# First node pass of a two-layer graph network: other stage lags and orders, and three products of four on GpSimd

**Trace summary.** One profiled execution on the slowest core, in us unless ns is written; L12 is line 12 of the kernel. 1 busy time (PEld: TensorE's weight loads), 2 busy tenths in 40 slices (PEclk: granted clock), 3 DMA queues, 4 the chain that ended last, 5 costly groups with the idle time before them and its releaser, 6 DMA issues. The chain is left out here.

```text
span 7472.2 us, 138716 instructions
## 1 busy us (share of the span) xinstructions
PE 5888.2 (79%) x33864; PEld 4312.4 (58%) x33864; DVE 6147.2 (82%) x19726; ACT 3479.9 (47%) x8144; POOL 5020.3 (67%) x5696
## 2 busy tenths in 40 slices
PE   7777777776777777767777767777599999999999
PEld 3566666665766666654444333434366666666666
DVE  8777777776988888877777777777799999999998
ACT  0355555555333333324333333333366666666665
POOL 0366666666777777766777777777466666666665
PEclk9899999998999999986666665656799999999999
DMA  6255555554333333321111111211122222222221
GB/s 287 84 167 168 168 167 166 165 168 146 86 86 89 92 92 92 92 78 45 48 49 50 52 51 52 53 52 50 50 75 73 72 72 72 74 74 72 72 72 61
DMA packets 613027, 697.00 MB, mean 93 GB/s; under 512 B 181024, under 2 KB 384967, under 8 KB 609355
## 3 DMA queue, kind: packets, MB, share of 16 engines
q1 hardware_dynamic: 531402, 531.56, 22.2%
q0 software_dynamic: 81536, 164.42, 8.1%
HBM read 349.94 MB, written 361.29 MB: 95 GB/s over the span
## 5 line engine op out<-in xcount | busy, mean ns | idle before, releaser
L1157 POOL DMA_INDIRECT e_rows<-x,e_gidx x784 | 789.6, 1007 | 295.0 <-issue 210.7
L609 DVE TENSOR_TENSOR e_prod<-e_wide,e_ps_aggs 128x2048 f32<-128x2048 f32 x392 | 877.9, 2281 | 25.3 <-ACT e_ps_aggs L566 23.8
L655 PE MATMUL e_ps_sum<-ident,e_prod 128*128 128x128 f32 x6272 | 783.8, 279 | 117.8 <-DVE e_prod L609 94.1
L1786 PEld LDWEIGHTS n_ps_y<-n_w,n_hidden 128*128 128x128 f32 x6272 | 776.4, 191 | 141.1 <-issue 95.6
L1786 PE MATMUL n_ps_y<-n_w,n_hidden 128*128 128x128 f32 x6272 | 846.1, 281 | 0.0
L655 PEld LDWEIGHTS e_ps_sum<-ident,e_prod 128*128 128x128 f32 x6272 | 707.1, 144 | 183.5 <-DVE e_prod L609 182.8
L1781 PE MATMUL n_ps_hid<-n_x3T,n_w 128*128 128x512 f32 x1568 | 791.9, 607 | 0.2 <-ACT n_x3T L1569 0.2
L1515 POOL TENSOR_TENSOR n_scales<-n_spreads,n_half 128x8 f32<-128x8 f32 x196 | 320.6, 1636 | 662.5 <-DVE n_spreads L1683 662.5
L1587 ACT ACTIVATE n_normed<-n_rectified,n_shift,n_scales 128x128 f32<-128x128 f32 x784 | 323.0, 482 | 508.3 <-POOL n_shift L1517 508.3
L1178 POOL DMA_INDIRECT attended<-e_outrow,e_sidx x392 | 395.6, 1009 | 209.4 <-issue 92.0
L1575 ACT ACTIVATE n_hidden<-n_ps_hid,n_b 128x512 f32<-128x512 f32 x784 | 510.8, 675 | 51.0 <-PE n_ps_hid L1781 44.9
(11 more groups left out here) (276 smaller groups left out, 16913.1 us busy)
## 6 DMA issues: line engine op xcount, KB each, us to landing
attended<-pre_zeros SPq DMA_DIRECT2D x28, 1792.0 KB, 43.2
bases<-n_bases SPq DMA_DIRECT2D x196, 256.0 KB, 2.8
wide<-n_softmax SPq DMA_DIRECT2D x196, 256.0 KB, 3.1
x<-n_x SPq DMA_DIRECT2D x196, 256.0 KB, 2.9
wide<-n_x SPq DMA_DIRECT2D x196, 256.0 KB, 3.0
n_rows<-x SPq DMA_DIRECT2D x196, 256.0 KB, 2.6
n_attended<-attended SPq DMA_DIRECT2D x196, 256.0 KB, 2.9
n_rows<-in_x SPq DMA_DIRECT2D x195, 256.0 KB, 2.8
```

The lines of the kernel that those rows point to most:

```text
L609: v.tensor_tensor(prod[:, j, :, :].rearrange("p k (h d) -> p k h d", h=HEADS0), wide[:, slot, j, 0:HM].rearrange("p (h k o) -> p k h o", k ...
L655: last = pe.matmul(tile, prod[:, j, k, :], ident[:, :], start=False, stop=(k == MIX - 1), is_transpose=True)
L1157: pool.indirect_dma_start(rows[:, slot, k, :], None, dram["x1"], bass.IndirectOffsetOnAxis(ap=gidx[:, slot, k:k + 1], axis=0)).then_inc(s_ ...
L1786: last = pe.matmul(p_y[slot % 2][:, j, :], hidden[:, k, j * P:(j + 1) * P], w2[:, k, :], start=False, stop=(k == CH - 1 and j == TILES - 1))
```

**Old kernel.**

- median of 3 runs: 7476.37 us
- profiled execution, its own time: 7473.45 us
- its span in the trace: 7472.2 us
- busy in the whole span: TensorE, VectorE, ScalarE, GpSimd: 5888.2, 6147.2, 3479.9, 5020.3 us
- the stretch 400 to 1400 us, all node pass: TensorE, VectorE, ScalarE, GpSimd: 769.32, 718.18, 584.56, 656.43 us
- the same stretch: granted TensorE clock, DMA share: 0.93, 0.52

**Task.**

```python
h = jnp.maximum(_layernorm(x, axis=-1), 0.0)
# inside the layer, per node (HEADS = 8, BASES = 4, HEAD_D = 16):
bases = jnp.einsum('nc,bcd->nbd', h, bases_W).reshape(n, BASES * HEAD_D)
w = h @ comb_W + comb_b
w = jax.nn.softmax(w.reshape(n, HEADS, BASES * N_AGG), axis=-1)
...
# the self loop's share of z = einsum('nhba,nbad->nhd', w, aggs): weight times basis, summed over the 4 bases
x = x + z + bias
```

**Patch.** All five engines' stage lists and SyncE's list get other lags, and on three engines another order. The self loop's four products, weight times basis, were split two on VectorE and two on GpSimd; now VectorE does the first and GpSimd the other three. The arithmetic is the same.

```diff
--- before.py
+++ after.py
@@ -803,7 +803,7 @@
                 sp.dma_start(node_rows(dram["x1"], GN * GROUP, g)[0], x1[:, two, :, :]).then_inc(s_put_x[two], 16)
                 sp.dma_start(node_rows(dram["wide"], GN * GROUP, g)[0][:, :, HM:HM + C], x1[:, two, :, :]).then_inc(s_put_x[two], 16)
 
-            skewed(sp, GN, (load, 0), (put_bases, 5), (put_softmax, 6), (put_x, 8), peel=2, width=RING)
+            skewed(sp, GN, (load, 0), (put_bases, 6), (put_softmax, 7), (put_x, 9), peel=2, width=RING)
             for i in range(3):
                 sp.wait_ge(s_put_b[i], 16 * len(range(i, GN, 3)))
                 sp.wait_ge(s_put_w[i], 16 * len(range(i, GN, 3)))
@@ -850,11 +850,11 @@
             def products_last(g, slot, turn):
                 two, three = slot % 2, slot % 3
                 pool.wait_ge(s_wself, g + 1)
-                for b in (2, 3):
+                for b in (1, 2, 3):
                     last = product(pool, b, two, bases[:, three, :, BD + b * D0:BD + (b + 1) * D0])
                 last.then_inc(s_prod_last, 1)
 
-            skewed(pool, GN, (shifts, 1), (scaled_bases, 2), (softmaxes, 3), (residuals, 3), (products_last, 3), width=RING)
+            skewed(pool, GN, (shifts, 1), (products_last, 5), (scaled_bases, 4), (softmaxes, 4), (residuals, 4), width=RING)
 
         @block.scalar
         def _(act):
@@ -911,7 +911,7 @@
 
             act.preload_act_table_set("natural_log_exp_and_others")
             act.wait_ge(s_ready, 1)
-            skewed(act, GN, (exponents, 3), (normalise, 1), (finish, 5), (copy_bases, 2), (columns, 1), (totals, 4), (scales, 0), width=RING)
+            skewed(act, GN, (exponents, 4), (columns, 2), (normalise, 1), (finish, 6), (copy_bases, 3), (scales, 0), (totals, 5), width=RING)
 
         @block.vector
         def _(v):
@@ -974,7 +974,7 @@
                 v.wait_ge(s_bases, g + 1)
                 if after(g, 2):
                     v.wait_ge(s_summed, g - 1)
-                for b in (0, 1):
+                for b in (0,):
                     last = product(v, b, two, p_bases[two][:, :, b * D0:(b + 1) * D0])
                 last.then_inc(s_prod, 1)
 
@@ -988,7 +988,7 @@
                     v.wait_ge(s_exp, g)
                 v.tensor_tensor(by_head(lower[:, :, :]), by_head(p_mix[slot % 2][:, :, :]), spread(top[:, :], MIX), ALU.subtract).then_inc(s_sub, 1)
 
-            skewed(v, GN, (row_moments, 0), (weight_sums, 3), (self_weights, 3), (products, 3), (tops, 2), (shift_down, 2), width=RING)
+            skewed(v, GN, (row_moments, 0), (weight_sums, 4), (self_weights, 4), (products, 4), (tops, 3), (shift_down, 3), width=RING)
 
         @block.tensor
         def _(pe):
@@ -1039,7 +1039,7 @@
                         last = pe.matmul(tile, prod[:, two, b, j, :], ident[:, :], start=False, stop=(b == BASES - 1), is_transpose=True)
                 last.then_inc(s_summed, 1)
 
-            skewed(pe, GN, (project, 2), (rows_back, 5), (turns, 1), (total, 4), width=RING)
+            skewed(pe, GN, (turns, 2), (project, 3), (rows_back, 6), (total, 5), width=RING)
 
 
 def edges1(nc, shape, keep, dram, edge_attr, ln_g, ln_b, wts, biases, We):
```

**Predicted.** The prediction took a loop of short waits between engines to bound the node pass at 7.81 us a group; at 7.0 us, 196 x 0.81 = 159 us saved, 7476 - 159 = 7317 us, range 7235 to 7405.

**Outcome.** The kernel now needs 2.7% less time.

The changed kernel takes 7276.3 us, the median of 4 runs (7270.85 to 7278.0), against 7477.26 us before: a ratio of 0.973, 95% interval 0.9713 to 0.9747. That is 201 us less. The node pass, from the issue of its first load to that of its last x1 store, goes from 1553.7 us (263.9 to 1817.6) to 1342.8 us (265.1 to 1607.9) in the two profiled executions, 211 us less. Everything behind it, which the change does not touch, took 5666.1 us instead of 5654.6, 11.5 us more.

The account below looks back on a forecast made before the run.

Parts of the forecast that it names:

- GpSimd's wait goes: Node pass: GpSimd's 2.63 us wait per group for ScalarE's bases copy goes; with 1.10 us third product, GpSimd takes 6.28.
- the x1 store keeps some of it: Node pass: later x1 stores delay ScalarE and GpSimd's next shift, about 13.8 us for two steps, 6.9 each.
- The term that was a little off: Node pass: step taken as 7.0 us instead of 7.81, saving 0.81 us over 196 groups, 159 us.
- The way to the other side: Node pass: old-length wait stays before GpSimd, third product adds 1.10 us a step: 216 us more, 7692 us; slower 0.07.

**Why the prediction was right, and what it left out.**

**What caused the gain.** The change gave new lists to four engines and to SyncE; one lag among them made the gain. Before the change GpSimd scaled the bases of a group in the step in which ScalarE copied them out, behind a normalisation that itself waited for GpSimd. That closed a loop of 7.81 us through two engines, in which GpSimd stood 2.63 us a group. Moving that one stage one step later in the kernel before, and nothing else, took 298.5 us off it (7476.9 to 7178.4 us). Putting that one lag back in the changed kernel, where the copy stands behind the store of the output rows, x1, made it 568 us slower (7844.1 us), slower than the kernel before. So this lag is the cause; the other lags and orders are not needed for the gain. By the length of the node pass, this lag alone gives 297 us (1553.7 to 1256.8), all the other lags and orders 20 us more (1236.5, with two products on each engine), and the new split takes 106 us back (1342.8).

**The step of the sum that held: GpSimd's wait goes.** The prediction took away 2.63 us of waiting per group and added 1.10 us for the third product, 6.28 us of GpSimd. In the changed kernel the wait is gone, a product takes 1.112 us, and GpSimd's busy time is 6.18 us a group (914.9 us for 148 groups). It set GpSimd just above TensorE, at 6.0 us; TensorE took 5.57 us a group there (823.9 us for 148), at a granted clock of 0.99 instead of 0.93.

**The step that held: the x1 store keeps some of it.** The prediction said that the stores of x1 come later, land some 6 us after the residual, and hold ScalarE and GpSimd's next shift, 13.8 us for two steps. The trace of the changed kernel has 6.15 us to the landing and 13.6 us for two steps. With a third x1 buffer it took 7177.5 us instead of 7276.3: the wait for the store costs 99 us, 0.50 us a group.

**The term that was a little off.** The 7.0 us a step had 0.1 us on top of the prediction's own 6.9; measured are 6.76. That makes 206 us for 196 groups, and 201 us were saved in the end instead of 159.

**The way to the other side.** The prediction priced an unbroken wait plus the third product at 7692 us. The old lags with the new split took 7684.6 us, with the 2.6 us of waiting in place: that price was right, and the lags are what kept the change off it. It was not the worst case: the new lags with the bases scaled one step too early took 7844.1 us.

**What the prediction did not say.** It added the third product to GpSimd's work, but did not ask whether the change would be better without the new split. Lengths of the node pass, from the first load's issue to the last x1 store's, tell the parts apart: 1553.7 us before, 1758.7 with the split alone, 1236.5 with the lags alone, 1342.8 with both. The lags are worth 317 us, and the third product on GpSimd costs 205 us with the old lags and 106 us with the new ones. With the new ones that is 0.54 us a group, half of the product's 1.11 us: the loop through the x1 store takes two steps and holds GpSimd's products once. VectorE gains only idle time from the split. The new lags with two products on each engine took 7159.5 us, 117 us under the changed kernel, with one small fill also moved from VectorE to GpSimd.

**The experiment that missed.** The new lags with the old split took 7261.2 us, where about 7175 was expected. Its node pass was as short as forecast; the last pass, which the edit does not touch, was 90 us longer than in the changed kernel, with 45 stops of 3.0 us on VectorE, one per turn of the loop over four groups (136.8 us in all, of which the pass made up a part). Moving one instruction from VectorE's stream ahead of that loop to GpSimd's took 101.6 us off the whole kernel and left none of the stops. The queue that the profile names instruction (q14) moved 277 packets with the stops and 53 without. The profile does not show what VectorE waits for in them, and why one instruction decides it was not shown. The other kernel with a forecast off in size, the single lag alone, was expected at 7300 us, with its loop through TensorE's total at 6.9 us, or 6.7 at full clock; it took 7178.4 us, 6.3 us a step, with a granted clock of 1.00.

**What to carry to other kernels.**

Look for the wait in which an engine stands for something that hangs on its own work of the same step: one more step of lag there opens the loop (298.5 us less here), and a run with that lag alone shows whether the rest of a rewrite pays. Moving work to an engine that stands in the loop that sets the step costs time however idle that engine looks: here 1.05 us a group of a 1.11 us product with the old lags and 0.54 us with the new ones. So split and schedule are timed apart. A later stage also releases its buffers later, and the store behind it may want one buffer more: here a third buffer gave 99 us.

**What the runs showed of the hardware that was not expected.**

With the new lags and the old split, one small fill on VectorE instead of GpSimd went with 101.6 us more (7261.2 against 7159.5), 94 of them in the last pass (2210.2 against 2116.1), as 45 stops of about 3 us on VectorE. The profile names them "issue", time in which it shows nothing that the engine waits for; the instruction queue moved 277 packets against 53. What links the fill, the packets and the stops was not shown. These are the last instruction of one turn and the first of the next, in the kernel with the fill on VectorE:

```profile
6026.25 0.16 DVE L1683 SCALAR_TENSOR_TENSOR n_spreads<-n_spreads,n_var 128x4 f32<-128x4 f32 x1
6029.42 0.69 DVE L1689 TENSOR_REDUCE n_logit<-n_weighed 128x4 f32<-128x512 f32 x1 [3.02 <-issue]
```

One small VectorE product (L954) took over five times as long as before in at least half of the steps of the kernel with the single lag changed, where GpSimd's softmax runs beside it:

```profile
1007.82 1.06 POOL L839 TENSOR_TENSOR n_softmax<-n_weights,n_inverse 128x512 f32<-128x512 f32 x1 [0.64 <-DVE n_inverse L950]
1007.86 1.07 DVE L954 TENSOR_TENSOR n_ps_small<-n_inverse,selfw 128x32 f32<-128x32 f32 x1
```

Between 400 and 1400 us that product took 0.199 to 0.202 us before, and 0.199 to 1.075 us there, with a median of 1.071 and a mean of 0.785. Here it ends at 1008.93 us, 0.05 us after the softmax. The softmax itself took 1.062 us on average, against 1.058 before. Why the product is the longer one was not shown.

TensorE's granted clock in the stretch 400 to 1400 us differed between the kernels: 0.85 with steps of 9.8 us, 0.87 with 8.9, 0.93 with 7.8, 0.99 with 6.8 and 1.00 with 6.2 to 6.3 us. TensorE's busy time per group was 6.8 us at 0.85, 6.0 at 0.93 and 5.5 at 1.00. How much of any difference in time the clock itself makes was not tried.
